# A four-layer graph network on one core: three moves in the engine orders of its first stage

**Profile.** The page is one execution under the profiler, slowest core; times in us unless marked ns, Lnnn a source line. Parts: engine busy times, 40 slices in busy tenths (PEclk is TensorE's granted clock), DMA queues, the critical chain, the costliest instruction groups (busy, mean ns, idle before and its releaser), DMA issues.

```text
span 2677.1 us, 76382 instructions
## 1 busy us (share of the span) xinstructions
PE 2560.2 (96%) x19585; PEld 2348.7 (88%) x19585; DVE 2598.0 (97%) x10403; ACT 2591.1 (97%) x16835; POOL 2563.4 (96%) x7329
## 2 busy tenths in 40 slices
PE   6899999999999999999999999999999999999977
PEld 4679999999999999999999999999999999999965
DVE  7879999999999999999999999999999999999998
ACT  5889999999999999999999999999999999999976
POOL 4799999999999999999999999999999999999975
PEclk9999999999999999999999999999999999999989
DMA  4410000000000000000000000000000000000012
GB/s 115 108 23 4 7 7 7 4 7 7 7 7 4 7 7 7 7 5 7 7 7 4 7 7 7 7 4 7 7 7 6 5 7 7 7 4 22 2 36 75
DMA packets 77830, 39.30 MB, mean 15 GB/s; under 512 B 28624, under 2 KB 77392, under 8 KB 77392
## 3 DMA queue, kind: packets, MB, share of 16 engines
q1 hardware_dynamic: 77392, 34.43, 4.9%
HBM read 23.93 MB, written 10.49 MB: 13 GB/s over the span
## 4 chain that ended last, share of the span: by engine, by line
ACT 88%; DVE 5%; issue 3%; PE 2%; POOL 1%; DMA 0%; SPq 0%; DVEq 0%; POOLq 0%; ACTq 0%
ACT JUNK L567 71%; ACT ARENA L553 11%; ACT STD L559 4%; ACT ARENA L499 1%; PE PS L900 1%; DVE ST L632 1%; DVE ARENA L781 1%; DVE X L861 1%; DVE X L875 0%; DVE MV L638 0%; POOL ARENA L402 0%; DVE NM L648 0%; DVE ARENA L685 0%; PE PS L947 0%; PE PS L948 0%
## 5 line engine op out<-in xcount | busy, mean ns | idle before, releaser
L402 POOL TENSOR_SCALAR ARENA<-NA,PB 128x128 f32<-128x128 f32 x6656 | 2305.9, 365 | 0.1
L781 DVE SCALAR_TENSOR_TENSOR ARENA<-PS,W,ARENA 128x128 f32<-128x128 f32 x8064 | 2135.1, 338 | 0.1
L567 ACT ACTIVATE JUNK<-PS 128x128 bf16<-128x128 f32 x7168 | 1973.4, 532 | 1.5 <-PE PS L988 1.5
L567 ACT ACTIVATION_READ_ACCUMULATOR JUNK<-PS 128x1 f32 x7168 | 1929.4, 464 | 0.0
L988 PE MATMUL PS<-NW2C,ARENA 128*128 128x128 f32 x13312 | 1820.1, 275 | 0.0
L988 PEld LDWEIGHTS PS<-NW2C,ARENA 128*128 128x128 f32 x13312 | 1736.8, 192 | 32.4
L982 PE MATMUL PS<-AROWS,SEL 128*128 128x512 bf16 x2048 | 782.4, 382 | 43.7 <-DVE ARENA L781 0.8
L553 ACT ACTIVATE ARENA<-NA,PB 128x128 f32<-128x128 f32 x1536 | 761.8, 705 | 3.3 <-POOL ARENA L366 3.3
L988 PEld LDWEIGHTS PS<-W2C,ARENA 128*128 128x128 f32 x3072 | 498.7, 191 | 30.5 <-ACT ARENA L553 0.3
L988 PE MATMUL PS<-W2C,ARENA 128*128 128x128 f32 x3072 | 508.4, 274 | 0.0
L982 PEld LDWEIGHTS PS<-AROWS,SEL 128*128 128x128 bf16 x2048 | 200.4, 98 | 140.5 <-DVE ARENA L781 139.2
(11 more groups left out here) (100 smaller groups left out, 781.9 us busy)
## 6 DMA issues: line engine op xcount, KB each, us to landing
ARENA<-in_adj SPq DMA_DIRECT2D x32, 256.0 KB, 4.1
a_scratch<-ARENA SPq DMA_DIRECT2D x16, 384.0 KB, 3.5
AROWS<-a_scratch SPq DMA_DIRECT2D x64, 96.0 KB, 2.1
X<-in_x SPq DMA_DIRECT2D x16, 256.0 KB, 4.1
ADJS<-in_adj SPq DMA_DIRECT2D x64, 64.0 KB, 1.8
out_x<-X SPq DMA_DIRECT2D x16, 256.0 KB, 2.4
W<-in_L_gnn_W SPq DMA_DIRECT2D x4, 64.0 KB, 3.1
B0R<-in_L_gnn_b SPq DMA_DIRECT2D x1, 64.0 KB, 4.6
```

What stands on the lines that cost most here:

```text
L402: ins = nc.gpsimd.tensor_scalar(HID[:, slot(k), u, :], NA[:, g // GPG * P:g // GPG * P + P], PB[:, j:j + 1], -BIG, ALU.min, ALU.max)
L567: ins = nc.scalar.activation(JUNK[:, b % (BANKS // 2), u, :], PS[:, b, u * P:u * P + P], ACT.Square, accum_out=VAR[:, slot(k) * UG + i, 2:3])
L781: ins = nc.vector.scalar_tensor_tensor(out=part, in0=z, scalar=W[:, pslot(k), w:w + 1], in1=part, op0=ALU.mult, op1=ALU.add)
```

**Old kernel.**

- time, median of 3 runs: 2679.56 us (2679.37 to 2680.2)
- time of the profiled execution: 2679.11 us
- its span in the trace: 2677.1 us
- PE busy over the span: 2560.2 us (96%)
- DVE busy: 2598.0 us (97%)
- ACT busy: 2591.1 us (97%)
- POOL busy: 2563.4 us (96%)
- 80 to 100 us of the span: PE, DVE, ACT, POOL busy: 17.19, 17.01, 17.87, 14.01 us
- granted TensorE clock, 80 to 100 us: 1.00

**Task.**

```python
h = jnp.maximum(_layernorm(x, axis=-1), 0.0)
x = x + relu(einsum('bnm,bmh->bnh', adj, h @ W) + b)              # layer 0
h = jnp.maximum(_layernorm(x, axis=-1), 0.0)
hi = h @ W1[:H]; hj = h @ W1[H:]                                  # layer 1, sender and receiver halves
y = relu(hi[:, :, None, :] + hj[:, None, :, :] + b1) @ W2 + b2
x = x + einsum('bij,bijh->bih', adj, layernorm(y) * gamma + beta)
h = jnp.maximum(_layernorm(x, axis=-1), 0.0)
x = x + (adj + I, normalised by degree) @ (h @ theta) + bias      # layer 2
h = jnp.maximum(_layernorm(x, axis=-1), 0.0)
x = x + mask * (relu(((1 + eps) * h + adj^T h) @ W1 + b1) @ W2 + b2)   # layer 3
```

**Change tried.** In every step of the first stage, three lists are reordered; no operation is added, removed or altered. On PE the transpositions of the adjacency go from first to third place, behind `a_and_b` and `agg0`. On ACT their copy out of PSUM (`keep_adjt`) goes from first to fourth. On DVE the copy of the receiver half (`keep_b`) goes between the second layer norm's statistics and its reciprocal, and `full_a` goes from the middle of the list to its end.

```diff
@@ block.scalar
             def step1(r, q):
-                on(keep_adjt, r, q, 0)
                 on(lambda n, c, k: norm_std(ln[1], n, c), r, q, 2)
                 on(keep_na, r, q, 3)
                 on(copy_agg0, r, q, 1)
+                on(keep_adjt, r, q, 0)
                 on(lambda n, c, k: norm_relu(ln[1], n, c, RS, NM, ln[1].scale), r, q, 2)
                 on(lambda n, c, k: norm_std(ln[0], n, c), r, q, 0)
                 on(part0, r, q, 3)
@@ block.vector
                 on(stats1, r, q, 2)
+                on(keep_b, r, q, 4)
                 on(scale_shift(ln[1]), r, q, 2)
-                on(keep_b, r, q, 4)
                 on(stats0, r, q, 0)
                 on(row_sums, r, q, 0)
-                on(full_a, r, q, 3)
                 on(scale_shift(ln[0]), r, q, 0)
                 on(residual1, r, q, 1)
+                on(full_a, r, q, 3)
@@ block.tensor
             def step1(r, q):
-                on(turn_adj, r, q, 0)
                 on(a_and_b, r, q, 3)
                 on(agg0, r, q, 1)
+                on(turn_adj, r, q, 0)
                 on(a_times_w2, r, q, 3)
                 on(out0, r, q, 1)
                 on(turn_h, r, q, 2)
```

**Effect.** Change in run time: -0.19%.

| | before | after |
|---|---|---|
| time, median of 20 runs each | 2679.35 us | 2674.38 us |
| lowest and highest of them | 2678.75, 2682.57 us | 2669.09, 2678.69 us |
| ratio of the times, with its 95% interval | | 0.9981 [0.9975, 0.9987] |
| the profiled execution | 2679.11 us | 2669.09 us |
| a step of the first stage | 7.36 us | 6.92 us |

A forecast was written before the change was run, and what follows sets the result against it. It took the first stage to be bound by a loop through PE, ACT and DVE. Some 0.26 us a step over 11 steps, about 3 us, plus half a microsecond of draining gave 2676.1 us, range 2672.5 to 2679.8.

The forecast's parts named there:

- The bound before the change: First stage: a loop through PE, ACT and DVE, PE's transpositions waiting for full_a, PE idle 0.98 us, step 7.36 us.
- The loop that closes next: First stage, new order: a loop of ACT and DVE, without PE's transpositions, sets the step.
- Its length: New ACT and DVE loop in the first stage: estimated 7.1 us, so a step gains some 0.26 us.
- The receiver half's copy: On DVE in the first stage: fills a time in which DVE waited for the root, costs the loop nothing.
- Filling: Start of the first stage, while its pipeline fills: gains nothing.
- Draining: End of the first stage: gains perhaps half a microsecond, since the residual no longer stands behind full_a.
- The second stage: After the first stage: starts earlier by the summed gain, 3.5 us, and keeps its length.
- The way to a slower time: First stage: transpositions' 0.63 us land wholly in the new loop, 7.7 us a step, 2684 us; chance of slower 0.07.

**Why the prediction was right, and which of its terms were off.**

**The cause.** The first stage is a ring of waits, and the change opens two rings at once: the one that set the step before, and a second one that was only 0.27 us shorter. Both start at `full_a` (L685, DVE) and meet in the aggregation (L900 with ADJT, PE), and both return from there through ACT's copy and ReLU to the next `full_a`. The step was 7.36 us.

The ring that set it goes from `full_a`, then ahead of the first norm in DVE's list, over the first norm's reciprocal and shifts on DVE (L643, L648) and ACT's ReLU (L499) to the aggregation. The other goes from `full_a` to the transpositions (L914) and PE's products (L947, L948). PE stands idle 0.98 us in it, and the profile's chain of waits leads through it, but it had slack. Before:

```profile
86.15 1.65 ACT L499 ACTIVATE ARENA<-X,NM,RS 128x128 f32<-128x128 f32 x4 [0.93 <-DVE NM L648]
...
86.89 1.02 PE L948 MATMUL PS<-ARENA,W1I 128*128 128x512 f32 x2
...
87.94 1.13 PE L900 MATMUL PS<-ADJT,ARENA 128*128 128x128 f32 x8
...
132.14 1.13 PE L900 MATMUL PS<-ADJT,ARENA 128*128 128x128 f32 x8 [0.69 <-ACT ARENA L499]
```

After:

```profile
86.01 1.02 PE L948 MATMUL PS<-ARENA,W1I 128*128 128x512 f32 x2
...
86.87 1.05 PE L900 MATMUL PS<-ADJT,ARENA 128*128 128x128 f32 x8
```

Before, the aggregation starts 0.14 us after the end of the ReLU (86.15 + 1.65 = 87.80) in each of the ten steps that follow the filling, and so it does at 132.14 us, where the trace records its wait for the ReLU; both times it takes 1.13 us. In the changed kernel, where the ReLU ends in time, it starts 0.86 us after the product's start instead of 1.05, and takes 1.05 us. So the ring through the transpositions would have allowed a step 0.19 + 0.08 = 0.27 us shorter, 7.09 us. The last full step before, in which no chunk is left to transpose, bears this out: from one copy of the aggregation (L512) to the next it still takes 7.37 us (125.94 to 133.31).

The two halves of the change fit these lengths. With DVE's moves alone `full_a` starts 1.62 us behind the first norm's root (91.06 to 92.68) instead of 0.89 (91.14 to 92.03). That opens the ring through the ReLU, since `full_a` no longer stands ahead of the reciprocal, and lengthens the one through the transpositions to 7.09 + 0.73 = 7.82 us, the measured step; PE waits 1.71 us in it. With the moves of PE and ACT alone the ring through the ReLU stays and gets the adjacency copy in addition: 7.36 + 0.49 = 7.85 us, the measured step. Those two kernels took 2692.72 and 2685.65 us, both slower than the 2679.36 us of before; together the moves give 6.92 us a step and 2674.38 us. From one copy of the aggregation to the next, the eleven full steps take 81.01 us before (52.30 to 133.31) and 76.10 after (53.37 to 129.47), 4.91 us less.

**The bound before the change** was said to be one loop through three engines, in which PE's transpositions wait for `full_a`, and not an engine's work. That a loop was the bound is right. Which loop is wrong: the one named was the shorter by 0.27 us, and taking only the transpositions off it gave no gain but a step of 7.85 us. The forecast of the time did not hang on this, since it took the 7.36 us from the trace and added up the new loop for itself.

**The loop that closes next** was said to run from ACT's first root over DVE's reciprocal, shifts, residual, `full_a` and second statistics, to ACT's second root, the copies and the ReLU. Right: the chain of waits of the changed kernel runs L648, L665, L685, L632, L638, L522, L512, L508, L499, and never through PE.

**Its length** was mis-sized: 7.1 us forecast, 6.92 measured, so 0.44 us gained a step where 0.26 was forecast. The forecast added up lengths and gaps as they stood in the old order, 7.09 us, and two of the gaps were waits that the new order fills or that fall away. On DVE, before:

```profile
92.03 0.75 DVE L685 SCALAR_TENSOR_TENSOR ARENA<-PS,SENT,ARENA 128x512 f32<-128x512 f32 x1 [0.38 <-ACT ARENA L527]
92.70 0.17 DVE L643 RECIPROCAL RS<-SD 128x4 f32<-128x4 f32 x1
...
93.40 0.68 DVE L665 SCALAR_TENSOR_TENSOR X<-PS,X 128x512 f32<-128x512 f32 x1
94.11 0.87 DVE L632 BATCH_NORM_STATS2 ST<-X 128x6 f32<-128x128 f32 x4
```

The statistics read the X that the residual has just written, and start 0.71 us after it. In the changed kernel `full_a` stands between: 0.59 us from the residual to `full_a` (91.50 to 92.09) and 0.66 from there to the statistics (92.75). Before, the two pieces cost 0.67 + 0.71 = 1.38 us, after 1.25: 0.13 us less. On ACT the copy of the aggregation, L512, began 0.74 us after L522 before (88.37 to 89.11), because the aggregation was not ready; after it begins 0.61 us behind it (87.35 to 87.96), 0.13 less. The summed 7.09 us and two handovers, 0.07, less these 0.26, and with the adjacency copy 0.02 longer, are 6.92 us. The forecast named the second wait but took only some 0.06 off for both.

The Trainium skill, "VectorE: DVE Perf Modes", section on the TRN2 errata, says that memory latency shows between VectorE instructions rather than within one. The trace agrees where one instruction reads the other's result: before, the statistics start 0.71 us after the start of the residual, which takes 0.68 us, so 0.03 us after its end. In the changed kernel `full_a`, which does not read the residual's result, starts 0.09 us before the residual ends, and the statistics start as much before the end of `full_a`. The statistics also wait by a semaphore for the residual; no run separates that from the memory's part.

**The receiver half's copy** was said to cost the loop nothing. Right: with it put back behind the second norm's shifts the step stays 6.92 us and the time 2674.19 us.

**Filling** was said to gain nothing. No gain or loss stands out of the scatter between executions. The aggregation's copy of the first full step starts at 52.30 us before and at 53.37 in the changed kernel, but at 52.03 in the kernel with the receiver half's copy put back, whose first four steps issue the same work in the same order, and at 52.37 in the one that keeps the old order of PE and ACT in the first four steps. That kernel took 2674.48 us, the changed kernel's time.

**Draining** was said to gain half a microsecond. It gains 0.3. From the aggregation's last copy to the last `full_a` it takes 14.31 us before (133.31 to 147.62) and 13.99 after (129.47 to 143.46). In the changed kernel `full_a` (132.57 us) and the receiver half's copy (134.43 us) stand in the chain of waits between the last residual and the last norm's shifts; with the receiver half's copy put back it is 13.87 us.

**The second stage** was said to start earlier by the sum and keep its length. It does where its rate is the same. In the execution with the receiver half's copy put back the first graph is summed at 194.24 us and the last at 2557.47, 2363.2 us apart, against 2362.8 before; the start is 5.6 us earlier and the whole 5.2 us.

**The way to a slower time**, that the transpositions' 0.63 us land in ACT's loop, did not come: they end at 88.36 us, while ACT is still in the copy of the aggregation (87.96 to 88.56), and the adjacency copy starts right behind that, at 88.45.

So the whole was forecast as 3.5 us gained and measured as 5.0. The eleven steps gained 4.9 us where 3 were forecast, and draining 0.3 where 0.5 was; the term that was off most is the length of the new loop. By the first graph's sum in the second stage the three traces with a step of 6.92 us have gained 4.4, 5.6 and 5.2 us, and what parts them arose while the pipeline filled.

**What to carry to other kernels.**

Where every engine is below its limit and a step repeats exactly, list all loops with their lengths before moving anything: two of nearly the same length, here 7.36 and 7.09 us, have to be opened together, and either half alone can lose more than both gain (here +6.3 and +13.4 us against -5.0). An idle time on one engine, even on the chain of waits, does not prove that its loop is the bound: here PE's 0.98 us lay in the shorter loop, because PE was held again a few operations later, for 0.19 us that no row shows as idle. What shows such a wait is the distance of two starts, compared with the same two where nothing holds them. When a new order is priced by differences of starts from the old trace, look at each difference for a wait that the new neighbour would fill; here two of 0.13 us each made the gain 0.44 instead of 0.26 us a step. A wait on TensorE's side of a loop has to be priced with the clock as well.

**What the runs showed of the hardware that was not expected.**

- TensorE's clock. With 0.98 us of idle in a step of 7.36 us the granted clock stayed at 1.00, the 2.4 GHz level, through the repeating steps. With 1.71 us in a step of 7.82 it fell to 1.2 GHz in a part of six steps of ten, and each of those took 9.50 us: 1.68 us more, over three times what the longer loop cost. It was the kernel with DVE's moves alone; no run varied this idle time by itself.
- A second rate of the second stage. Its instructions and their order are the same in all six kernels, yet a graph takes 37.50 us in the traces of the kernel before, of the one with the receiver half's copy back and of the one that fills in the old order, and 37.41 in those of the changed kernel and of the two halves of the change. Over 63 graphs that is 5.7 us. Each trace holds one of the two rates from the second graph on. The three executions with the faster rate are also the fastest of their kernels, by 2.9 to 4.9 us before the next; one of 25 executions of the unchanged kernel took 2673.57 us against a median of 2679.36, 5.8 less, which fits the faster rate too, though only its whole time is known. As far as this goes, the medians compare the slower rate with itself. The difference lies in ScalarE's operations: at either rate ScalarE is busy without a gap (150.00 us of the 150 from 800 us on), and one activation of L567 takes 537 or 538 ns in the three slower traces and 521 or 522 in the three faster ones. What chooses the rate was not tried and stays open; a pair of single profiles can differ by it, and here it doubled the gain that the two profiled executions show.
- VectorE beside GpSimd. While the biases' parts are made, the same operation on the same shape took 1.24 us with GpSimd at work (L698 at 36.29 us, under L375 and L379 of GpSimd) and 0.29 us without (L698 at 41.91 us), in the changed kernel. The Trainium skill, "SBUF — State Buffer", section "Who interferes with whom", has the two share one pair of ports under an exclusive lock for some operations; these rows agree, and no run here separates the cause.
